# Starting the slice stage of a graph-and-attention kernel during the last five neighbour sums of layer 2

### Which function is being tuned?

```python
# x: [3125, 256]; src, dst: 53125 edges, self-loops included
def sage(x, W_proj, b_proj, W_l, b_l, W_r):
    xp = relu(x @ W_proj + b_proj)
    aggr = segment_sum(xp[src], dst) / count            # mean over neighbours
    out = aggr @ W_l + b_l + x @ W_r
    return out / max(norm(out), eps)

h = relu(sage(layernorm(x), layer 1))
x = x + sage(h, layer 2)                                # x1 in the kernel

z = layernorm(x)                                        # slice stage, H = 8 heads, G = 64 slices
w = softmax((z @ W_x + b_x) @ W_slice + b_slice over temperature)   # [3125, 8, 64]
token = (w^T @ (z @ W_fx + b_fx)) / (sum of w + 1e-5)   # sums over all 3125 rows
q, k, v = token @ W_q, token @ W_k, token @ W_v
tokens_out = softmax(q k^T * scale) @ v
return x + (w @ tokens_out) @ W_out + b_out
```

### Which lines change?

Twenty of the 25 sums need to be done now before the slice stage begins. Its buffers are cut from the columns of the count matrix that those 20 sums have read, and the weights of the middle part, with its own larger buffers, from `y`, the other operand of the sums, after the last sum. TensorE does the first turn behind the 21st sum, passes 0 to 2 behind the 22nd to 24th, then the 25th sum, then the other passes. VectorE and ScalarE do the work that finishes the last five tiles between their passes, the last tile's at pass 6. The slice sums follow five passes behind the logits (LAG 4 before).

```diff
-    LAG = 4
+    LAG = 5
+        EARLIER, END_AT = CT * (CH - 1), 6          # 20, 6
@@ SyncE
-            sp.wait_ge(agg_done[1], T)
+            sp.wait_ge(agg_done[1], EARLIER)
             ...
+            for j in range(CT):
+                load_xr(1, EARLIER + j, j, False, CH - 1)
+                load_res(EARLIER + j, j, False)
             ...
+            sp.wait_ge(agg_done[1], T)
             sp.dma_start(wfx, ...)
             sp.dma_start(wo, ...)
@@ GpSimd
-            pool.wait_ge(agg_done[1], T)
+            pool.wait_ge(agg_done[1], EARLIER)
             ...
+            for p in range(4):
+                slice_pass(p)
+            for j in range(CT):
+                store_x1(EARLIER + j, j)
+            for p in range(4, T + 2):
+                slice_pass(p)
+                if p == END_AT:
+                    store_x1(LAST, 0)
@@ TensorE
-                with pe.Fori(1, CH) as ch:
+                with pe.Fori(1, CH - 1) as ch:
                     chunk(ch)
+                for j in range(CT):
+                    sum_tile(1, CH - 1, j, general, lambda t: None)
+                    if j == 0:
+                        pe.wait_ge(f_ones, 2)
+                        turn_f(0)
+                    else:
+                        pe.wait_ge(slice_w_in, 32)
+                        slice_pass(j - 1)
                 chunk(CH, 1)
 ...
-            for p in range(T + LAG):
-                ...
+            for p in range(CT - 1, T + LAG):
+                slice_pass(p)
@@ ScalarE
+            for p in range(CT):
+                if p == 0:
+                    slice_pass(p)
+                squares(1, EARLIER + p, p)
+                if p == CT - 1:
+                    norms(1, CH - 1, CT)
+                if p > 0:
+                    slice_pass(p)
+            squares(1, LAST, 0)
+            for p in range(CT, T + 3):
+                if p == END_AT:
+                    norms(1, CH, 1)
+                slice_pass(p)                       # stds(...) in it at END_AT
@@ VectorE
+            for t in range(X_SLOTS):
+                normed(t)
+            finish(1, CH - 2, CT)
+            combine(1, CH - 1, 0, EARLIER)
             ...
+            for p in range(CT - 1):
+                combine(1, CH - 1, p + 1, EARLIER + p + 1)
+                slice_pass(p)
+            finish(1, CH - 1, CT)
+            combine(1, CH, 0, LAST)
+            for p in range(CT - 1, T + 1):
+                if p == END_AT:
+                    finish(1, CH, 1)
+                    moments(EARLIER - CT, T)
+                if p == END_AT + 2:
+                    inverses(EARLIER - CT, T, 2)
+                slice_pass(p)
```

More of the change, by code:

```diff
@@ L169, in over_adj, with over_y, __init__, take @@
             return Region(adj[:, :, :].rearrange("p a b -> p (a b)")[:, 0:2 * adj_words].bitcast(F32), adj_words)
+        def over_y():
+            return Region(y[:, :, :].rearrange("p t c -> p (t c)").bitcast(F32), T * C)
+        class Runs:
+            def __init__(self, base, rows, width, free):
+                self.base, self.width, self.free = base, width, [[s, 0] for s in rows]
+                self.limit = free
+            def take(self, shape, dt=F32):
+                n = 1
+                for s in shape[1:]:
+                    n *= s
+                words = n if dt in (F32, I32) else (n + 1) // 2
+                run = next(run for run in self.free if run[1] + words <= self.limit)
+                part = Region(self.base[:, run[0] * self.width + run[1]:(run[0] + 1) * self.width], self.limit - run[1])
+                run[1] += (words + 1) // 2 * 2
+                return part.take(shape, dt)
         def over_work():
@@ L277, in bass_gnn_ffn_kernel @@
         w_tr = r.take([P, 2 * PAIRS, T * P], F16)
-        f_wp = r.take([P, R, 2, HG], F16)
-        f_wh, f_wl = f_wp[0:TN, :, 0, :], f_wp[0:TN, :, 1, :]
+        row_words = (N + 1) // 2
+        r = Runs(r.base, range(-(-r.at // row_words), T), row_words, CN * (CH - 1) // 2)
+        f_wp = [r.take([P, 2, HG], F16) for _ in range(R)]
+        f_wh, f_wl = [w[0:TN, 0, :] for w in f_wp], [w[0:TN, 1, :] for w in f_wp]
+        f_e = [r.take([TN, HG]) for _ in range(E_SLOTS)]
+        f_w = [r.take([TN, HG]) for _ in range(E_SLOTS)]
+        f_xh = r.take([TN, HALF_SLOTS, C + 8], F16)
+        f_xl = r.take([TN, HALF_SLOTS, C], F16)
+        f_in = r.take([TN, R, C])
+        f_xn = r.take([TN, X_SLOTS, C + 8])
+        f_xT = r.take([P, 2, 2, KC, TN], F16)
+        wxs = r.take([P, 2, KC, HG], F16)
+        y_in = r.take([TN, R, C])
+        y_o = r.take([TN, R, C])
+        bfx4 = r.take([P, HG])
+        g_blocks = r.take([P, PAIRS, P])
+        v_blocks = r.take([P, PAIRS, P])
+        a_blocks = r.take([P, PAIRS, P])
         ident16 = r.take([P, P], F16)
         f_first_row = r.take([P, P])
[L282 to L288, removed]
         f_mx = r.take([TN, E_SLOTS, H])
@@ L292, in bass_gnn_ffn_kernel @@
         f_rs = r.take([TN, E_SLOTS, H])
-        wxs = r.take([P, 2, KC, HG], F16)
         bxs = r.take([P, HG], BF16)
@@ L296, in bass_gnn_ffn_kernel @@
         w_unit = r.take([TN, H])
-        wfx = r.take([P, KC, INNER])
-        bfx4 = r.take([P, HG])
         wq = r.take([D, D])
@@ L303, in bass_gnn_ffn_kernel @@
         wv_two = r.take([P, P])
-        wo = r.take([P, PAIRS, C])
         bo = r.take([P, C])
@@ L309, in bass_gnn_ffn_kernel @@
         nr4 = r.take([P, P])
-        s_sb = r.take([P, PAIRS, C])
-        sT = r.take([P, KC, HG])
         tokT = r.take([P, PAIRS, G])
[L313 to L316, removed]
         am = r.take([P, PAIRS])
@@ L320, in bass_gnn_ffn_kernel @@
         a_r = r.take([P, PAIRS])
+        r = over_y()
+        wfx = r.take([P, KC, INNER])
+        wo = r.take([P, PAIRS, C])
+        s_sb = r.take([P, PAIRS, C])
+        sT = r.take([P, KC, HG])
+        vw = r.take([P, PAIRS, C])
         t_half = r.take([P, 2, PAIRS, C], F16)
-        y_in = r.take([TN, R, C])
-        y_o = r.take([TN, R, C])
         assert PAIRS == 4
@@ L490, in _ @@
             load_rows(last_res, x_t[LAST], last_in)
-            with sp.Fori(1, CH) as ch:
+            with sp.Fori(1, CH - 1) as ch:
                 for j in range(CT):
@@ L494, in _ @@
                     load_res(CT * ch + j, j, False)
-            sp.wait_ge(agg_done[1], T)
-            sp.wait_ge(fold_stored, 16)
-            sp.wait_ge(bias_stored, 16)
             def load_f(t):
@@ L503, in load_f @@
                 load_rows(f_in[:, t % R, :], x1_dram[t], f_loaded[t % R])
-            sp.wait_ge(x1_stored[0], 16)
+            sp.wait_ge(agg_done[1], EARLIER)
+            sp.wait_ge(fold_stored, 16)
+            sp.wait_ge(bias_stored, 16)
+            for j in range(CT):
+                sp.wait_ge(x1_stored[j], 16)
             load_f(0)
+            load_f(1)
             sp.dma_start(wxs, wxs_dram).then_inc(slice_w_in, 16)
-            for j in range(1, CT):
-                sp.wait_ge(x1_stored[j], 16)
-                load_f(j)
             sp.wait_ge(f_ones, 1)
             sp.dma_start(bxs[0:3], bxs_dram).then_inc(slice_w_in, 16)
+            load_f(2)
+            load_f(3)
+            for j in range(CT):
+                load_xr(1, EARLIER + j, j, False, CH - 1)
+                load_res(EARLIER + j, j, False)
             sp.dma_start(wq, W_q).then_inc(qk_in, 16)
             sp.dma_start(wk, W_k).then_inc(qk_in, 16)
-            for j in range(CT):
-                sp.wait_ge(x1_stored[j], 16 * CH)
             for t in range(R, R + LAG):
                 load_f(t)
-            sp.dma_start(wfx, W_fx.rearrange("(k p) c -> p k c", p=P)).then_inc(mid_w_in, 16)
             sp.wait_ge(mid_clear, 8)
@@ L525, in _ @@
                 sp.dma_start(wv_two[part, part], W_v).then_inc(mid_w_in, 16)
+            sp.dma_start(bo[0:1], b_out.rearrange("(a c) -> a c", a=1)).then_inc(mid_w_in, 16)
+            sp.wait_ge(agg_done[1], T)
+            sp.dma_start(wfx, W_fx.rearrange("(k p) c -> p k c", p=P)).then_inc(mid_w_in, 16)
             sp.dma_start(wo, W_out.rearrange("(k p) c -> p k c", p=P)).then_inc(mid_w_in, 16)
-            sp.dma_start(bo[0:1], b_out.rearrange("(a c) -> a c", a=1)).then_inc(mid_w_in, 16)
             for t in range(T):
@@ L531, in _ @@
                     sp.wait_ge(mid_dve, BY_DVE["last_low"])
-                sp.dma_start_transpose(w_tr[:, :, t * P:(t + 1) * P], f_wp[:, t % R].rearrange("p h c -> p (h c)")).then_inc(wT_in[t % R], 16)
+                sp.dma_start_transpose(w_tr[:, :, t * P:(t + 1) * P], f_wp[t % R].rearrange("p h c -> p (h c)")).then_inc(wT_in[t % R], 16)
+                if t + R + LAG == EARLIER:
+                    for j in range(CT):
+                        sp.wait_ge(x1_stored[j], 16 * CH)
                 if t + R + LAG == LAST:
@@ L713, in _ @@
             general_sums_back(1, 0, CT)
-            with pool.Fori(1, CH) as ch:
+            with pool.Fori(1, CH - 1) as ch:
                 general_sums_back(1, ch, CT)
```

(153 more changed lines are left out.)

### Where does the old version spend its time?

One profiled execution on the slowest core, in us unless ns is written; L12 is line 12 of the kernel. 1 busy time (PEld: TensorE's weight loads), 2 busy tenths in 40 slices (PEclk: granted clock), 3 DMA queues, 4 the chain that ended last, 5 costly groups with the idle time before them and its releaser, 6 DMA issues.

```text
span 655.1 us, 13556 instructions
## 1 busy us (share of the span) xinstructions
PE 599.1 (91%) x3806; PEld 442.1 (67%) x3806; DVE 368.5 (56%) x1031; ACT 279.2 (43%) x627; POOL 157.8 (24%) x225
## 2 busy tenths in 40 slices
PE   3988988999999999999999999999993899998892
PEld 2776877677777777777777666666661566666892
DVE  3759977786576666667522143323345777775331
ACT  2334656776676676666633010101012666653100
POOL 3182200001011011011012011011105688872241
PEclk9879999999999999999999999999996999999997
DMA  6323352201111111111117631133114565654362
GB/s 147 88 74 99 89 71 56 69 10 39 34 48 39 34 47 39 31 47 40 33 47 186 162 86 53 50 94 94 51 44 130 121 109 111 105 96 103 99 201 62
DMA packets 66968, 51.37 MB, mean 78 GB/s; under 512 B 35509, under 2 KB 62992, under 8 KB 66859
## 3 DMA queue, kind: packets, MB, share of 16 engines
q1 hardware_dynamic: 60555, 36.29, 23.1%
q0 software_dynamic: 6368, 14.51, 8.6%
HBM read 27.63 MB, written 16.54 MB: 67 GB/s over the span
## 4 chain that ended last, share of the span: by engine, by line
PE 75%; DVE 6%; issue 6%; POOL 5%; DMA 2%; SPq 2%; ACT 1%; DVEq 0%; POOLq 0%; ACTq 0%
PE ps L892 41%; PE ps L810 6%; PE ps L796 6%; PE ps L802 6%; PE ps L830 6%; PE ps L1154 5%; POOL adj L748 3%; POOL adj L733 2%; DMA work<-in_x 1%; PE ps L786 1%; PE ps L1041 1%; SPq L399 1%; DMA adj<-x_scratch 1%; PE ps L846 1%; DVE adj L1774 1%
## 5 line engine op out<-in xcount | busy, mean ns | idle before, releaser
L892 PE MATMUL ps<-y,adj 125*125 125x512 f16 x1250 | 302.0, 379 | 1.8 <-ACT adj L1215 1.8
L892 PEld LDWEIGHTS ps<-y,adj 125*125 (+1 forms) x1250 | 160.5, 136 | 76.8 <-ACT adj L1215 2.0
L1215 ACT ACTIVATE adj<-ps 128x500 f16<-128x500 f32 (+1 forms) x156 | 117.6, 757 | 58.2 <-PE ps L830 57.4
L1628 DVE SCALAR_TENSOR_TENSOR work<-ps,rcnt,work 125x256 f32<-125x256 f32 x100 | 48.2, 482 | 88.2 <-PE ps L892 63.2
L1459 DVE TENSOR_TENSOR work<-work,low_t 128x512 f16<-128x512 f16 x157 | 66.0, 420 | 23.9 <-PE ps L830 21.9
L1245 ACT ACTIVATE ps<-work 125x256 f32<-125x256 f32 x50 | 20.3, 407 | 124.1 <-DVE work L1628 124.1
L687 POOL DMA_DIRECT2D y_scratch<-work x24 | 12.9, 537 | 245.6 <-DVE work L1427 245.6
L830 PEld LDWEIGHTS ps<-work 128*128 128x128 f16 x628 | 49.4, 98 | 29.7 <-DVE work L1460 0.7
L1460 DVE TENSOR_TENSOR work<-work,key_t 128x500 f16<-128x500 f16 x157 | 64.7, 412 | 0.0
L830 PE MATMUL ps<-work 128*128 128x125 f16 x628 | 62.3, 221 | 0.1
L810 PE MATMUL ps<-wl,work 128*125 128x256 f32 x200 | 54.3, 395 | 5.0 <-DVE y L1427 4.5
(11 more groups left out here) (207 smaller groups left out, 692.7 us busy)
## 6 DMA issues: line engine op xcount, KB each, us to landing
work<-in_x SPq DMA_DIRECT2D x50, 112.0 KB
work<-xr_scratch SPq DMA_DIRECT2D x50, 112.0 KB
adj<-x_scratch SPq DMA_DIRECT2D x50, 112.0 KB
xr_scratch<-work POOLq DMA_DIRECT2D x25, 125.0 KB, 2.3
x_scratch<-work POOLq DMA_DIRECT2D x25, 125.0 KB, 2.2
out<-adj POOLq DMA_DIRECT2D x25, 125.0 KB, 2.3
y_scratch<-work POOLq DMA_DIRECT2D x24, 125.0 KB, 2.2
xr_scratch<-work SPq DMA_DIRECT2D x25, 112.0 KB
```

Of the source, the lines that this page charges most:

```text
L892: last = pe.matmul(ps[0:TN, j % AGG_BANKS[k], :], adj[0:TN, t, bass.ds(TN * n, TN)], y[0:TN, t, :], start=(t == 0), stop=(t == LAST))
L1215: act.activation(adj[:, :, bass.ds(g * SUB * D5, SUB * D5)].rearrange("p s (q d) -> p q s d", q=SUB), ps[:, BANK[q % GC], 0:SUB * KEYS].re ...
L1628: last = dve.scalar_tensor_tensor(out=o, in0=ps[0:TN, j % AGG_BANKS[k], half * C:(half + 1) * C], scalar=rcnt[0:TN, bass.ds(n, 1)], in1=o, ...
```

### What were the times without the change?

| what | value |
|---|---|
| time, median of 3 runs | 660.94 us (659.1 to 663.8) |
| profiled execution, its own time | 657.09 us |
| span of its trace | 655.1 us |
| TensorE matmul busy | 599.1 us (91%) |
| TensorE weight load busy | 442.1 us (67%) |
| VectorE busy | 368.5 us (56%) |
| ScalarE busy | 279.2 us (43%) |
| GpSimd busy | 157.8 us (24%) |
| mean granted TensorE clock, share of full | 0.976 |

### Did it help?

The edit saved 2.4% of the run time.

The changed kernel takes 645.13 us (median of 4 runs, 644.82 to 645.71) and the kernel before 662.37 us (4 runs, 659.1 to 664.42): 17.2 us less, a ratio of 0.9756 with a 95% interval of 0.9726 to 0.9786. The profiled executions took 645.08 and 657.09 us.

What follows compares the result with a forecast made beforehand. It saw 13.6 us of start-up before the first softmax, then passes of 3.34 us with little room on any engine. Softmax 24 moving from 585.67 to 575.5 saves 10 us, giving 650.7 us, range 643 to 659.

Steps and rivals of the forecast that it cites:

- hiding the start-up: Before the first softmax: loads and first turn fit behind the last five sums, 27 us; softmax 24 begins 10 us earlier.
- the longer lag: In the slice stage's passes: may take some of TensorE's waits for GpSimd away, with little of that in the sum.
- forecast: 5.7: At the last sum: three passes of logits and turns, 1.9 us each, move ahead, so it ends 5.7 us later, near 497.7.
- The term for the extra work: In the later passes: the last tile's finish, the moments and ScalarE's table switches take 4 us together, an estimate.
- The 3.34: From first to 25th softmax in the kernel before: 24 passes take 80.07 us, 3.34 us each.
- 501 and 70 and 4: Toward the last softmax: softmax 3 near 501, 21 passes of 70 us, 4 us of extra work; softmax 24 near 575.5.
- The way to lose: In the overlap: four engines block one another, sums stall and the clock falls; 15 us of stalls give 666 us.

### Why was the prediction right in its time, and wrong in where the time came from?

**The main cause of the gain is the lag, which the prediction had left out of its sum.** It put 10 us on hiding the start-up and said of the longer lag that little of it was in the sum. Raising the lag from 4 to 5 in the kernel before, with the slots for rows that are sized by it and nothing else, took it from 662.22 to 648.63 us, 13.6 us less (12.3 by the ratio of 0.9815). In the traces the stretch from the 20th sum to the end of the slice sums fell from 131.4 to 120.9 us by that alone, and to 116.6 with the whole change: 10.5 of 14.8 us, of which 8.9 lie from the fourth softmax on, where the lag acts. At lag 4 the logits of a pass stood on TensorE behind matmuls that waited for GpSimd's low halves of the weights. Once round, from a softmax over the quotient and the low half to those matmuls, the next logits and their softmax, took 6.98 us and closed two passes on; that is the 3.49 us of a pass. At lag 5 it would close three passes on, 2.33 us a pass, and TensorE's own work, 3.07 us, is the limit. With lag 6 a pass was no shorter than with 5. All this could be read before: TensorE's wait for GpSimd stood in the trace every second pass, 0.55 us, and less in the passes between.

**The two parts overlap.** The early start with the lag left at 4 took 651.67 us, 10.6 less than the kernel before beside it (9.1 by the ratio of 0.9863). So each part alone brings 13.6 and 10.6 us, and taken out of the changed kernel one at a time they give back 6.5 (the lag) and 3.5 (the early start). The lag leads by 3.0 us either way, but the runs of those two kernels overlap a little (646.53 to 649.36 and 648.70 to 653.67); in the traces the stage is 120.9 and 124.7 us, a lead of 3.8, where two traces of one kernel differ by 1.8.

**The early start does what was said of it, for less in the end.** Alone it came close to the forecast's 10 us and 650.7 us. In the traces it was worth 6.7 us alone and 4.3 us on top of the lag. Against the kernel with the lag alone it saves 10.5 us of start-up: 13.8 us from the last sum to the first softmax there, 3.3 from the last sum to the fourth softmax here. It pays 6.6 us of that back, as the last sum ends so much later with three passes ahead of it (forecast: 5.7). The passes themselves gain almost nothing: three of them, 8.5 us, moved ahead of the last sum, but the other 21 took 72.9 us for 64.6, with stalls of about 7 us against the forecast's 4 and steady passes of 3.13 us for 3.07.

**The term for the extra work was mis-sized.** The last tile's finish, the moments and the table switches were put at 4 us. From the sixth softmax to the ninth, where they fall, three passes took 15.98 us where three are 9.3 at the 3.1 of the passes behind them: 6.7 us. With the two square roots there left out, and with them two table loads, it was 14.35 us, so the loads are 1.6 us of it. Most of the rest is work in VectorE's and ScalarE's order ahead of the copy that TensorE waits for, 3.1 us of waiting even without the loads, and the lower clock behind that pause.

**A pass was counted wrongly.** The prediction took the softmax that starts at 585.67 us for the 25th. It is that of the 24th tile; the chain of the kernel before has the 25th 3.74 us later:

```profile
589.41 0.66 DVE adj L1766
```

So 80.07 us were 23 passes of 3.48 us, and not 24 of 3.34. The 3.34 made the forecast about 3 us too short over 21 passes; measured against 585.67 in place of 589.41, its gain was 3.7 us too small. (Its terms, 501 and 70 and 4, also make 575, not 575.5.) The forecast put the last softmax at 575.5 us; in the changed kernel's trace it came at 577.77, or 574.8 without the 3 us by which the sums had begun to run late. That the place was nearly right is luck, by errors that cancelled: passes shorter than the true 3.48 were assumed without the lag that made them so. The time of 645.13 us lies in the stated range, 5.6 us below its 650.7, and not by the way that the sum took.

**The way to lose did not come about.** The four engines did not block one another while the sums ran: between 480 and 500 us TensorE was busy 18.98 of 20 us at the full granted clock.

**The clock.** In the kernel before the granted clock was 0.50 of full from 498 to 510 us, which is 1.2 GHz, the lower of TensorE's two levels (the other is 2.4); TensorE had stood idle from 491.97 us on, for 8.26 us. The six main logits matmuls took 2.82 us in the first two passes and 1.46 in the steady ones. With the early start it was 1.00 from 480 to 518 us, and 0.50 only around 522 to 524, behind the pause of 3.54 us. The Trainium skill, TensorE: Matmul & The Clock Gate, Part 1, says that the array falls to the lower level after idling and comes back with work; both traces agree, with these numbers.

**What stays open.** The time fell by 17.2 us and the changed stretch of the traces by 14.8, one execution of each kernel. The kernel before varies by 8 us from run to run with the lower mean granted clock in the longer ones, and a second trace of it had a start-up that brought the first softmax 3.8 us later; where its slowest executions lose their time was not traced.

### What carries over to other kernels?

In a software pipeline over several engines, add up once round every ring that ends in a wait of the busiest engine, and divide by the number of passes that it spans: here 6.98 us over two passes was the pass, and one more slot of lag turned a wait into nothing. A small wait that comes back in each pass can be worth as much as one large gap, and is to be counted before anything is overlapped. Work that is moved into a pipeline's passes costs time where it stands in an engine's order ahead of what the busiest engine waits for: here 6.7 us where 4 had been put.

### What had not been expected

A switch of ScalarE's table between the exponential and the square root took 1.28 us, and the next function began 0.02 us behind it; leaving out two such switches bought 1.6 us of the 2.56. The Trainium skill, ScalarE: Activation LUTs, What ACT_TABLE_LOAD costs, gives about 1283 ns for the load, which the trace shows, and about 1380 ns of drain beside it. ScalarE's timeline of the changed kernel shows no such time ahead of the load, in which the measurement decides:

```profile
511.16 0.62 ACT L1379 ACTIVATE adj<-adj 125x512 f32<-125x512 f32 x1
511.80 1.28 ACT L1298 ACT_TABLE_LOAD   x1
513.09 0.20 ACT L1298 ACTIVATE work<-work 125x1 f32<-125x1 f32 x1
```

With the early start a steady pass took 3.13 us of TensorE time, with the lag alone 3.07, for the same matmuls at the same granted clock of 1.00; the six main logits matmuls took 1.34 to 1.42 us in the chain of the one and 1.30 in that of the other. Why was not tried.

The 20th sum of layer 2 was done at 465.0 to 465.5 us in five traces and at 468.0 and 468.7 in the two others (the changed kernel, and the early start with lag 4), through the same code. In those two the granted clock was 0.91 and 0.92 from 80 to 100 us, and 1.00 in the five. What made it is open. Times that differ by 3 us can come from there, and the lengths of the changed stage leave it out.
